# Three unread products around a change of block, and the router's feature products over 128 rows

## The chip, the cores and the metric

The kernel runs on all eight cores of one Trainium2 chip. Each core computes one half (512 rows) of one of four sequences, with nothing passed between cores. The metric is the time of one execution on the device in microseconds (us), that of the slowest core. A core has five engines with instruction queues of their own: TensorE (PE in the profile: matrix products; PEld are its weight loads), VectorE (DVE), ScalarE (ACT), GpSimd (POOL) and SyncE (SP, which here only issues loads and stores). They run side by side and meet at semaphores.

## The reference

Two layers of attention, cross attention and a feed-forward part, all in float32. What matters here is the end of the first layer's attention, its router:

```python
outs = [local_out, mid_out, delta_out, v_direct]        # four branches, 4 heads of 64
feats = []
for o_ in outs:
    feats += [o_.mean(-1), jnp.var(o_, -1, ddof=1)]
for i in range(4):
    for j in range(i + 1, 4):
        feats.append((outs[i] * outs[j]).mean(-1))       # 14 features of 4 heads: 56
router_feat = jnp.concatenate([hidden_states] + feats, -1)   # 256 + 56
h1 = silu(router_feat @ r_w1 + r_b1)                     # 312 -> 624
logits = (h1 @ r_w2 + r_b2).reshape(B, L, H, 4)          # 624 -> 16
p = softmax(logits) * 0.96 + 0.01
mixed = sum(p[..., i:i+1] * outs[i] for i in range(4))   # then two norms and @ Wo
```

## The kernel before

The program is a row of blocks. In each, every engine runs its own list of instructions, and a block begins on all engines only when all five have come to the end of the one before. The order of the work is written out by hand; there is no planner. A core's 512 rows are four tiles of 128 (`NB`).

The block around the first half of the change is the second of `delta_attention`, which computes the delta rule. At its end TensorE also does the router's products on x: `router_x` (L823 to L826) multiplies the 256 input features by one of five strips (`RC`) of `r_w1`, 125 or 124 wide, into a bank of its own, and leaves the sum open (`stop=False`). The last two strips (L893, L894) are TensorE's last work of the block. VectorE meanwhile adds up the features into `F` (L1288), and its last five instructions scale them (L1326 to L1330).

The next block is in `route`. TensorE turns `F` tile by tile (L1413), turns the context (L1418), and adds the feature products to the five open sums (L1423): weights `rw1f` of 56 rows, `fT` streaming. ScalarE copies the turned features to `fT` (L1503) and makes silu of each strip (L1509). The logits are 20 products of 16 columns (L1433). VectorE sums the absolute ternary weights for the next layer (L1557, L1558); a small product on TensorE (L1426) carries that sum across rows. Then VectorE does the softmax in two halves and weighs the four branches of each tile (L1592); TensorE adds the weighed branches up, turned, by streaming the identity (`join`, L1448), and goes on with sums of squares (L1457), scales (L1467) and the output product (L1474). VectorE ends the block with a layer norm (L259).

SyncE has a list of its own in that block: the loads of this and later stages (norm, head and rest loads), a load of 2 MB into `bv` (L1397), the store of a row of position biases that TensorE and ScalarE make in the block (L1400, waits for `b_c`), a wait for that store to land (L1401), and 16 loads that read it back, shifted, as `bias` (L1407). Most DMA issues go through one helper and stand under its line, L201.

In the first block (L367 to L394) SyncE issues nearly all early loads, in the order of its list, and GpSimd five small loads, then fills four buffers with zeros, waits for the small loads, and makes 25 diagonal matrices from them ("taps", L396).

A float32 product of TensorE shows in the trace as two MATMUL records; a transpose as one.

Of the kernel before, what the change touches and what calls it, by code (L numbers as in the profile page):

```python
# [20 lines left out]
ACT = mybir.ActivationFunctionType  # L21
# [51 lines left out]
BLK = 16  # L73
QD = 32
OWN_TAPS = 16
BROW = MEM - 1 + G


# [43 lines left out]
def decoder(nc, A, out):  # L122
    ctx = ExitStack()
    with ctx:
        def sb(name, shape, dt=F32, c=ctx):
            return c.enter_context(nc.sbuf_tensor(name, shape, dt))
# [12 lines left out]

        ident = sb("ident", [P, P])  # L140
        rw1 = sb("rw1", [P, ND, RH])
        rw1f = sb("rw1f", [NF * H, RH])
        rb1 = sb("rb1", [RM, RC])
        rw2 = sb("rw2", [RM, RC, H * NOUT])
        rb2 = sb("rb2", [P, H * NOUT])
# [8 lines left out]
        bk = sb("bk", [P, ND, BANK])  # L154
        ctok, f1, ywkv = gram[0:MEM, 0, :], xwkv[:, :, :].bitcast(BF16), bk

        F = sb("F", [P, NB, NF, H])
        sm = sb("sm", [P, NB, NOUT * H])
        s2_ = sb("s2_", [P, NB, NOUT * H])
        stat = sb("stat", [P, 3, 32])  # L160
# [6 lines left out]
        def chunks(a):  # L167
            return a.rearrange("(c p) n -> p c n", p=P)
# [31 lines left out]
        def load(eng, dst, src, done):  # L200
            eng.dma_start(dst, src, allow_slow_non_contiguous=True).then_inc(done, 16)  # L201

        def tiles(a):
# [8 lines left out]
            (localw[:, :, :], chunks(A["L0_attn_local_w"])), (halves[:, :], A["c_halves"]),  # L212
        ]
        router_loads = [
            (rw1[:, :, :], chunks(A["L0_attn_r_w1"][0:D, :])), (rw1f[:, :], A["L0_attn_r_w1"][D:, :]),
            (rw2[0:RM, 0:RC - 1, :], A["L0_attn_r_w2"][0:RM * (RC - 1), :].rearrange("(c p) n -> p c n", p=RM)),
            (rw2[0:RH - RM * (RC - 1), RC - 1, :], A["L0_attn_r_w2"][RM * (RC - 1):RH, :]),
            (rb1[0:RM, 0:RC - 1], A["L0_attn_r_b1"][0:RM * (RC - 1)].rearrange("(c p) -> p c", p=RM)),
# [94 lines left out]
        def delta_attention(sems):  # L313
# [3 lines left out]
            with st:  # L317
# [3 lines left out]
                def lsem(n):  # L321
                    return sem(n, sems)
# [27 lines left out]
                with sA:  # L350
                    xpT = sb("xpT", [P, ND, G], F32, sA)
                    accq, accs = sb("accq", [P, ND, G], F32, sA), sb("acckv", [P, 2 * ND, 2 * G], F32, sA)
                    rawq, raws = sb("rawq", [P, ND, KQ - 1 + G], F32, sA), sb("rawkv", [P, 2 * ND, KQ - 1 + 2 * G], F32, sA)
                    proj_b, tanh_b, proj, copied, convd, tails, tails_c = (lsem(n) for n in (
                        "proj_beta", "tanh_beta", "proj", "proj_copied", "conv_done", "q_tails", "q_tails_copied"))
                    turns = Turn("x_prefix", xb, xpT, 6, sems), Turn("x_own", xa, xT, 4, sems)
                    betas_at = 2 * (ND + 1)

# [10 lines left out]
                    with nc.Block() as block:  # L369
                        @block.sync  # L370
                        def _(sp):
                            load(sp, ident[:, :], A["c_ident"], ident_in)
                            for b in range(NB):
                                load(sp, xb[:, b, :], A["x"][b * P:(b + 1) * P, :], prefix_in)
                            for i, n in ((1, "L0_attn_Wk"), (2, "L0_attn_Wv")):
                                load(sp, wqkv[:, :, i * D:(i + 1) * D], chunks(A[n]), kv_in)
                            load(sp, xa[:, :, :], tiles(A["x"][G:2 * G, :]), x_in)
                            load(sp, wqkv[:, :, 0:D], chunks(A["L0_attn_Wq"]), q_in)
                            for dst, src in delta_loads + router_loads:
                                load(sp, dst, src, delta_in)  # L380
                            for dst, src in ctx_loads:
                                load(sp, dst, src, ctx_in)

                        @block.gpsimd
                        def _(pool):
                            for dst, src in conv_loads:
                                load(pool, dst, src, conv_in)
                            do = Steps(pool, pool_step, counts)
                            do(pool.memset(S[:, :, :, :], 0.0), lag=1)
                            do(pool.memset(W_pre[:, :, :], 0.0), lag=1)  # L390
                            do(pool.memset(O4[:, :, 2, :], 0.0), lag=1)
                            pool.wait_ge(ident_in, 16)
                            do(pool.memset(T_pre[:, :, :], 0.0), lag=1)
                            pool.wait_ge(conv_in, 16 * len(conv_loads))  # L394
                            for k in range(KM):
                                do(pool.tensor_scalar(tap_of(k), ident[:, :], midw[:, 0, k:k + 1], None, ALU.mult), lag=1)  # L396
# [254 lines left out]
                with nc.Block() as block:  # L651
# [9 lines left out]
                    def _(pe):  # L661
# [161 lines left out]
                        def router_x(m_):  # L823
                            w = min(RM, RH - m_ * RM)
                            for c in range(ND):
                                pe.matmul(PS[0:w, R1_BANKS[m_], :], rw1[:, c, m_ * RM:m_ * RM + w], xT[:, c, :], start=c == 0, stop=False, skip_group_check=True)  # L826
# [65 lines left out]
                                router_x(2)  # L892
                        router_x(3)  # L893
                        router_x(4)  # L894

                    @block.scalar
                    def _(act):
# [435 lines left out]
        def route(retired):  # L1333
# [4 lines left out]
            with st:  # L1338
                def tb(name, shape, dt=F32):
                    return sb(name, shape, dt, st)  # L1340

                fT = tb("fT", [NF * H, G])
                mixT = tb("mixT", [P, ND, G])
                mixsq = tb("mixsq", [P, 2, ND, P])
                h1 = tb("h1", [RM, RC, G])
# [41 lines left out]
                with nc.Block() as block:  # L1387
# [22 lines left out]
                    def _(pe):  # L1410

                        for b in range(NB):
                            m = pe.transpose(PS[0:NF * H, 7, b * P:(b + 1) * P], F[:, b, :, :].rearrange("p f h -> p (f h)"), ident[:, :])  # L1413
                        m.then_inc(ft, 1)

                        pe.wait_ge(ctx_in, 16 * len(ctx_loads))
                        for c in range(ND):
                            m = pe.transpose(PS[:, 5, c * MEM:(c + 1) * MEM], ctok[:, c * P:(c + 1) * P], ident[0:MEM, 0:MEM])  # L1418
                        m.then_inc(c_t, 1)
                        for m_ in range(RC):  # L1420
                            w = min(RM, RH - m_ * RM)
                            pe.wait_ge(ftc, 1)
                            pe.matmul(PS[0:w, R1_BANKS[m_], :], rw1f[:, m_ * RM:m_ * RM + w], fT[:, :], start=False, stop=True, skip_group_check=True).then_inc(r1, 1)  # L1423
# [74 lines left out]
                    @block.scalar  # L1498
                    def _(act):
                        do = Steps(act, act_step, counts)  # L1500
                        table_for(act, do, ACT.Silu)
                        act.wait_ge(ft, 1)
                        do(act.activation(fT[:, :], PS[0:NF * H, 7, :], ACT.Copy), ftc, lag=1)  # L1503
                        act.wait_ge(c_t, 1)
                        do(act.activation(cT[:, :, :].rearrange("p c m -> p (c m)"), PS[:, 5, 0:ND * MEM], ACT.Copy), c_tc, lag=1)
                        for m_ in range(RC):
                            w = min(RM, RH - m_ * RM)
                            act.wait_ge(r1, m_ + 1)
                            do(act.activation(h1[0:w, m_, :], PS[0:w, R1_BANKS[m_], :], ACT.Silu, bias=rb1[0:w, m_:m_ + 1]), r1c)  # L1509
                        table_for(act, do, ACT.Exp)  # L1510
                        for half in range(2):
                            act.wait_ge(lr, half + 1)
                            v = lg[:, half * NB // 2 * H:(half + 1) * NB // 2 * H, :]
                            do(act.activation(v, v, ACT.Exp), ex, lag=1)

                        act.wait_ge(b_p, 1)
                        for n in range(2):
                            w = min(512, BROW - n * 512)
                            do(act.activation(browsb[:, n * 512:n * 512 + w], PS[0:XH, 3 + n, 0:w], ACT.Copy), b_c, lag=1)
                        do(act.activation(far[:, :].rearrange("p (q a r) -> p a q r", q=4, a=2), PS[:, 4, 2 * P:2 * P + XH].rearrange("p (a q r) -> p a q r", a=2, q=4), ACT.Copy), b_c, lag=1)  # L1520
                        act.wait_ge(lift_r, 1)
                        do(act.activation(f2[:, :, :].rearrange("p c n -> p (c n)"), w2f, ACT.Sign, bias=lift[:, 0:1]), lag=1)
                        for b in range(NB):
                            act.wait_ge(mx, b + 1)
                            if b >= 2:
                                act.wait_ge(ms_p, 1)
                            do(act.activation(mixsq[:, b % 2, :, :], PS[:, b, 0:D].rearrange("p (c i) -> p c i", c=ND), ACT.Square), sq_r, lag=1)
                            do(act.activation(mixT[:, :, b * P:(b + 1) * P], PS[:, b, 0:D].rearrange("p (c i) -> p c i", c=ND), ACT.Copy), mt_c, lag=1)

                        act.wait_ge(k_p, 1)  # L1530
                        act.wait_ge(xz, 2)
                        for c in range(ND):
                            at = (ND + c) * MEM
                            for j in range(2):
                                do(act.activation(xk[:, c, j, 0:MEM], PS[:, 5, at:at + MEM], ACT.Copy, scale=headmask[:, j:j + 1]), xk_c, lag=1)
                        act.wait_ge(lift_r, 2)
                        do(act.activation(f1[:, :, :].rearrange("p c n -> p (c n)"), w1f, ACT.Sign, bias=lift[:, 0:1]), lag=1)
# [1186 lines left out]
```

## Time and profile before

| | |
|---|---|
| time, median of 3 timed runs | 490.38 us (489.67 to 491.13) |
| profiled execution: span of the slowest core (core 0) | 488.1 us |
| what lies between the two | 2.3 us |
| TensorE busy | 402.3 us (82%) |
| VectorE busy | 312.6 us (64%) |
| ScalarE busy | 216.4 us (44%) |
| GpSimd busy | 69.1 us (14%) |

No time is listed for the profiled execution other than its span: from its first instruction to its last, on each core. What lies around the span is read off the timed runs. The busy shares are means over a long row of different stages; TensorE's 82% says that it has the most work, not that it sets the time of a given stage. The granted clock is the share of TensorE's 2.4 GHz that the chip let it have; it is 1.00 or 0.50 (1.2 GHz), and a window that holds both shows a value between.

### The profile page before, as it was taken

To read this page: it belongs to the slowest core of one execution; us is meant where nothing else is said; L and a number is where in the kernel's file an instruction comes from. 1 tells how busy PE (TensorE), PEld (TensorE's weight loads), DVE (VectorE), ACT (ScalarE), POOL (GpSimd) and SP (SyncE) were. 2 spreads that over 40 slices of the span, in tenths; PEclk is the share of its full clock that TensorE was granted. 3 is DMA by queue.
4 is the path that set the end of the run, shared out by engine and by line. 5 is a ranking of instruction groups with operands and counts; after the bars stand their busy time and mean duration, and the time that the engine had idled before them with its cause. 6 is when DMAs were issued, how large, how long until landed. Compare 5 with 4: busy or idle time off the path is not lost.

```text
span 488.1 us, 6746 instructions; the slowest of 8 cores (483.7 to 488.1 us)
## 1 busy us (share of the span) xinstructions
PE 402.3 (82%) x2201; PEld 308.5 (63%) x2203; DVE 312.6 (64%) x854; ACT 216.4 (44%) x602; POOL 69.1 (14%) x88
## 2 busy tenths in 40 slices
PE   2994998979889799869798888899999986995850
PEld 1463556869776378754677357588888875874520
DVE  0596894868988854754868988547502435477667
ACT  1566328774733233144765744122222474880200
POOL 7940114421019100001001100000000000001000
PEclk9987999999999755987799999999999898898585
DMA  7730000000023148650000042300000000000001
GB/s 184 168 107 3 0 1 1 1 2 1 1 62 111 31 117 202 99 182 3 3 0 0 16 158 52 121 2 0 1 0 1 0 1 2 0 2 0 1 0 43
DMA packets 22851, 20.51 MB, mean 42 GB/s; under 512 B 10523, under 2 KB 21304, under 8 KB 22304
## 3 DMA queue, kind: packets, MB, share of 16 engines
q1 hardware_dynamic: 22656, 20.04, 15.1%
q0 software_dynamic: 160, 0.04, 0.2%
q8 instruction: 17, 0.28, 0.2%
q14 instruction: 18, 0.15, 0.1%
HBM read 19.51 MB, written 0.56 MB: 41 GB/s over the span
## 4 chain that ended last, share of the span: by engine, by line
PE 34%; DVE 14%; ACT 6%; issue 3%; ACTq 0%; DVEq 0%
PE PS L2177 6%; PE PS L2184 6%; PE PS L1705 5%; PE PS L1687 3%; PE PS L2265 2%; ACT sc L1715 2%; PE PS L2141 2%; PE PS L2642 2%; DVE sc L1751 1%; PE PS L2257 1%; PE PS L301 1%; PE PS L1696 1%; PE PS L1818 1%; PE PS L1980 1%; PE PS L2155 1%
## 5 line engine op out<-in xcount | busy, mean ns | idle before, releaser
L2177 PE MATMUL PS<-bias,bk 128*128 128x256 f32 x128 | 32.8, 381 | 1.5 <-ACT bias L307 1.5
L2184 PE MATMUL PS<-bv,xvw 128*128 128x256 f32 x128 | 32.5, 379 | 0.0
L2218 ACT ACTIVATE xvw<-PS 128x256 f32<-128x256 f32 x32 | 12.3, 384 | 40.8 <-PE PS L2177 40.7
L1715 ACT ACTIVATE sc<-PS,minus_max,rq 128x78 f32<-128x78 f32 x64 | 25.7, 432 | 5.4 <-DVE minus_max L1744 5.3
L2534 POOL TENSOR_TENSOR resid<-xa,bet 128x512 f32<-128x512 f32 x2 | 2.5, 1263 | 176.4 <-DVE xa L259 176.4
L2177 PEld LDWEIGHTS PS<-bias,bk 128*128 128x128 f32 x128 | 24.0, 190 | 5.1 <-ACT bias L307 2.0
L2184 PEld LDWEIGHTS PS<-bv,xvw 128*128 128x128 f32 x128 | 24.3, 190 | 3.4
L1705 PE MATMUL PS<-xvw,pT 128*128 128x256 f32 x80 | 20.9, 417 | 0.2 <-ACT pT L1723 0.2
L1705 PE MATMUL PS<-O,pT 128*128 128x256 f32 x80 | 19.8, 402 | 0.2 <-ACT pT L1723 0.2
L1155 DVE SCALAR_TENSOR_TENSOR branch<-ywq,midw,branch 128x512 f32<-128x512 f32 x24 | 18.6, 774 | 0.3
L1705 PEld LDWEIGHTS PS<-xvw,pT 128*128 128x128 f32 x80 | 16.2, 209 | 3.6 <-issue 1.2
L492 DVE SCALAR_TENSOR_TENSOR acckv<-rawkv,convw,acckv 128x512 f32<-128x512 f32 x24 | 17.7, 808 | 0.6 <-ACT acckv L459 0.5
L1705 PEld LDWEIGHTS PS<-O,pT 128*128 128x128 f32 x80 | 16.0, 205 | 2.6 <-issue 0.4
L2265 PE MATMUL PS<-xT,ywq 128*128 128x256 f32 x64 | 15.3, 387 | 1.5 <-ACT xT L307 1.5
L1715 ACT ACTIVATE sc<-sc,minus_max 128x77 f32<-128x77 f32 x32 | 11.0, 347 | 11.0 <-DVE minus_max L1737 10.9
L1696 PE MATMUL PS<-ident,sc 128*128 128x128 f32 x80 | 11.5, 285 | 5.1 <-DVE sc L1751 5.1
L2227 DVE TENSOR_TENSOR xb<-xa,PS 128x512 f32<-128x512 f32 x2 | 1.4, 688 | 21.9 <-PE PS L2184 21.9
L1687 PE MATMUL PS<-O,hidden 128*128 128x160 f32 x64 | 12.8, 360 | 3.1 <-ACT spare L1718 2.3
L1723 ACT ACTIVATE pT<-PS 128x512 f32<-128x512 f32 (+1 forms) x24 | 11.2, 526 | 9.2 <-PE PS L1696 8.9
L307 ACT ACTIVATE xT<-PS 128x512 f32<-128x512 f32 x8 | 4.8, 597 | 23.5 <-PE PS L301 23.5
L1739 DVE TENSOR_REDUCE score_max<-PS 128x8 f32<-128x624 f32 (+1 forms) x12 | 9.7, 805 | 8.0 <-PE PS L1687 7.9
L692 PE MATMUL PS<-ywq,T_own 128*128 128x512 f32 x32 | 14.5, 595 | 0.0
(482 smaller groups left out, 1037.1 us busy)
## 6 DMA issues: line engine op xcount, KB each, us to landing
bk<-in_L_xattn_Wkv SPq DMA_DIRECT2D x1, 2048.0 KB
bv<-in_L_attn_k SPq DMA_DIRECT2D x1, 2048.0 KB, 12.4
bk<-in_L_attn_kT SPq DMA_DIRECT2D x1, 2048.0 KB, 9.4
bv<-in_L_attn_v SPq DMA_DIRECT2D x1, 2048.0 KB, 10.2
bias<-biasrow SPq DMA_DIRECT2D x16, 77.0 KB, 4.3
ywq<-in_L_ffn_w1T SPq DMA_DIRECT2D x1, 1024.0 KB, 6.9
ywo<-in_L_ffn_w2T SPq DMA_DIRECT2D x1, 1024.0 KB, 9.5
ywq<-in_L_xattn_Wq SPq DMA_DIRECT2D x1, 1024.0 KB, 6.7
```

What stands on the lines that cost most here:

```text
L492: do(dve.scalar_tensor_tensor(acc_of(o, own), raw_of(o, own, k), convw[:, o, k:k + 1], acc_of(o, own), ALU.mult, ALU.add), convd if k == K ...
L692: m = pe.matmul(PS[:, TAP_BANK, :], tap_of(k), window(0, k, KM), start=k == 0, stop=k == KM - 1)
L1155: do(dve.scalar_tensor_tensor(dst, v, by, dst, ALU.mult, ALU.add), br_r if job == len(taps) - 1 else None, lag=0 if same else 1)
L1687: m = pe.matmul(PS[:, bank, first * KP:(first + 2) * KP], lhs, rhs, start=True, stop=True)
L1696: m = pe.transpose(PS[:, 4 + n, k % 4 * P:(k % 4 + 1) * P], sc[:, b % 2, :, :].rearrange("p h m -> p (h m)")[:, k * P:(k + 1) * P], ident[ ...
L1705: m = pe.matmul(PS[:, 7, 0:D], pT[:, k, :], self.valued[:, k, :], start=k == 0, stop=k == KC - 1)
L1715: do(act.activation(sc[:, b % 2, s, 0:self.keys], src, ACT.Exp, bias=nm[:, b % 2, s:s + 1], scale=1.0 if self.rq is None else self.rq[:, b ...
L1723: do(act.activation(pT[:, ks[0]:ks[-1] + 1, :].rearrange("p k i -> p (k i)"), PS[:, 4 + n, 0:len(ks) * P], ACT.Copy), self.copied, lag=1)
L2177: m = pe.matmul(PS[:, 4 + k % 2, 0:W], bk[:, c, n * P:(n + 1) * P], xsT[:, c, half * W:(half + 1) * W], start=c == 0, stop=c == ND - 1)
L2184: m = pe.matmul(PS[:, 6 * half + i, 0:D], gl[:, k % 3, i * P:(i + 1) * P], bv[:, n, :], start=n == 0, stop=n == BC - 1)
L2218: do(act.activation(gl[:, k % 3, :], PS[:, 4 + k % 2, 0:W], ACT.Gelu), b_g)
L2265: m = pe.matmul(PS[:, base + 1 + j % 3, o % 2 * W:(o % 2 + 1) * W], ywq[:, c, o * P:(o + 1) * P], xT[:, c, half * W:(half + 1) * W], start ...
```

## The change

Four things. TensorE gets two products of 512 columns behind its last product of the delta block, and one of 256 columns in the router's block between the turning of the context and the feature products; nobody reads any of the three, and later products write over them. `F`, `fT` and `rw1f` grow from 56 to 128 features, the 72 new ones zero, and the turning of `F`, its copy and the feature products go over all 128 rows. GpSimd gets two fills with zeros ahead of its others, and SyncE waits for the first of them before it issues the loads from `delta_loads` on, as the router's weights are loaded over a part of the zeros.

```diff
+KEEP_ROUTER = 2
-        rw1f = sb("rw1f", [NF * H, RH])
+        rw1f = sb("rw1f", [P, RH])
-        F = sb("F", [P, NB, NF, H])
+        F = sb("F", [P, NB, P // H, H])
-            (rw1[:, :, :], chunks(A["L0_attn_r_w1"][0:D, :])), (rw1f[:, :], A["L0_attn_r_w1"][D:, :]),
+            (rw1[:, :, :], chunks(A["L0_attn_r_w1"][0:D, :])), (rw1f[0:NF * H, :], A["L0_attn_r_w1"][D:, :]),
...
 # first block, SyncE
                             load(sp, wqkv[:, :, 0:D], chunks(A["L0_attn_Wq"]), q_in)
+                            sp.wait_ge(spare_r, 1)
                             for dst, src in delta_loads + router_loads:
 # first block, GpSimd
                             do = Steps(pool, pool_step, counts)
+                            do(pool.memset(rw1f[:, :], 0.0), spare_r, lag=1)
+                            do(pool.memset(F[:, :, NF:P // H, :], 0.0), lag=1)
                             do(pool.memset(S[:, :, :, :], 0.0), lag=1)
 # delta block, end of TensorE's list
                         router_x(3)
                         router_x(4)
+                        for _ in range(KEEP_ROUTER):
+                            pe.matmul(PS[:, 5, :], ident[:, :], xT[:, 0, :], start=True, stop=True)
 # router's block, TensorE
-                            m = pe.transpose(PS[0:NF * H, 7, b * P:(b + 1) * P], F[:, b, :, :].rearrange("p f h -> p (f h)"), ident[:, :])
+                            m = pe.transpose(PS[:, 7, b * P:(b + 1) * P], F[:, b, :, :].rearrange("p f h -> p (f h)"), ident[:, :])
...
                         m.then_inc(c_t, 1)
+                        pe.matmul(PS[:, 6, 0:D], ident[:, :], xT[:, 0, 0:D], start=True, stop=True)
                         for m_ in range(RC):
 # router's block, ScalarE
-                        do(act.activation(fT[:, :], PS[0:NF * H, 7, :], ACT.Copy), ftc, lag=1)
+                        do(act.activation(fT[:, :], PS[:, 7, :], ACT.Copy), ftc, lag=1)
```

## Rows read from the trace of the kernel before

**Rows 1.** The page: span of the slowest core; granted clock in 40 slices.
```profile
span 488.1 us, 6746 instructions; the slowest of 8 cores (483.7 to 488.1 us)
...
PEclk9987999999999755987799999999999898898585
```

**Rows 2.** Windows of core 0: length, busy time (instructions) by engine, clock, DMA.
```profile
166.00:167.00 1.00, 0.56 (x1) 0.49 (x2) 1.00 (x1) 0.57 (x2) 0.00 (x0) 0.50 0.47 94
...
192.00:194.00 2.00, 2.00 (x16) 2.00 (x15) 0.00 (x0) 0.24 (x1) 0.00 (x0) 0.74 1.07 338
```

**Rows 3.** Timeline of TensorE, core 0: start, length, line, out<-in, shapes, count [idle before].
```profile
44.91 3.65 PE L667 MATMUL PS<-ident,kT 128*128 128x128 f32 x16 [7.09 <-PEq L369]
...
159.42 3.65 PE L826 MATMUL PS<-xT,rw 128*125 128x512 f32 x8
165.10 0.60 PE L1413 MATMUL PS<-ident,F 128*56 128x128 f32 x4 [2.03 <-PEq L651]
165.54 0.30 PE L1418 MATMUL PS<-ident,gram 77*128 77x77 f32 x2
166.44 8.89 PE L1423 MATMUL PS<-fT,rw1f 56*125 56x512 f32 x10 [0.61 <-ACT fT L1503]
175.27 0.58 PE L1426 MATMUL PS<-wsum,ones 128*128 128x2 f32 x2
175.71 8.69 PE L1433 MATMUL PS<-rw,h 125*128 125x16 f32 x40
...
186.94 8.51 PE L1448 MATMUL PS<-ident,wO 128*128 128x128 f32 x48
195.29 0.95 PE L1457 MATMUL PS<-msw,mixsq 128*128 128x4 f32 x8
196.10 2.03 PE L1448 MATMUL PS<-ident,wO 128*128 128x128 f32 x16
```

**Rows 4.** Timeline of VectorE, core 0.
```profile
58.72 1.45 DVE L1198 STREAM_TRANSPOSE U<-PS 32x512 f32<-32x512 f32 x2
...
164.36 0.19 DVE L1330 TENSOR_SCALAR F<-s_ 128x64 f32<-128x64 f32 x1
...
182.35 1.22 DVE L1592 TENSOR_TENSOR wO<-O,lg 128x1024 f32<-128x1024 f32 x1
...
208.63 1.38 DVE L259 TENSOR_SCALAR xa<-xb,mv,rstd 128x256 f32<-128x256 f32 x4
```

**Rows 5.** Timeline of SyncE's queue, core 0: loads and stores as they are issued.
```profile
183.07 0.43 SPq L201 DMA_DIRECT2D bv<-in_L_attn_k  x1
187.94 0.96 SPq L1400 DMA_DIRECT2D biasrow<-browsb  x1
195.63 9.25 SPq L1407 DMA_DIRECT2D bias<-biasrow  x16
210.51 0.37 SPq L201 DMA_DIRECT2D ywq<-in_L_xattn_Wq  x1
```

**Rows 6.** Waits of SyncE's queue from 160 to 212 us, core 0, core 2.
```profile
SPq L1387 <- PEq L1387: 5.4, 1, 5.4
...
SPq L1387 <- PEq L1387: 4.9, 1, 4.9
```

**Rows 7.** Timeline of GpSimd, core 0.
```profile
5.04 1.82 POOL L389 MEMSET S<- 128x2048 f32 x1
...
12.80 10.29 POOL L396 TENSOR_SCALAR T_own<-ident,midw 128x128 f32<-128x128 f32 x16 [2.41 <-DMA midw<-in_L_attn_mid_w]
```

**Rows 8.** DMA issues: size, us from issue to landing.
```profile
bv<-in_L_attn_k SPq DMA_DIRECT2D x1, 2048.0 KB, 12.4
```

**Rows 9.** Window of core 0 at the end of TensorE's first transposes.
```profile
49.00:50.00 1.00, 1.00 (x7) 1.00 (x7) 0.86 (x6) 1.00 (x4) 0.00 (x0) 0.66 0.00 0
```

**Rows 10.** Windows at the start of the next block, core 0, then core 2.
```profile
210.54:213.50 2.96, 2.95 (x11) 2.54 (x12) 1.73 (x3) 1.19 (x2) 0.14 (x1) 0.50 0.12 25
...
208.98:215.23 6.25, 6.25 (x19) 5.12 (x20) 1.73 (x3) 1.79 (x3) 0.14 (x1) 0.50 0.85 279
```

More of the change, by code:

```diff
@@ L353, in delta_attention @@
                     rawq, raws = sb("rawq", [P, ND, KQ - 1 + G], F32, sA), sb("rawkv", [P, 2 * ND, KQ - 1 + 2 * G], F32, sA)
-                    proj_b, tanh_b, proj, copied, convd, tails, tails_c = (lsem(n) for n in (
-                        "proj_beta", "tanh_beta", "proj", "proj_copied", "conv_done", "q_tails", "q_tails_copied"))
+                    proj_b, tanh_b, proj, copied, convd, tails, tails_c, spare_r = (lsem(n) for n in (
+                        "proj_beta", "tanh_beta", "proj", "proj_copied", "conv_done", "q_tails", "q_tails_copied", "spare_rows_zeroed"))
                     turns = Turn("x_prefix", xb, xpT, 6, sems), Turn("x_own", xa, xT, 4, sems)
@@ L1340, in tb @@
                     return sb(name, shape, dt, st)
-                fT = tb("fT", [NF * H, G])
+                fT = tb("fT", [P, G])
                 mixT = tb("mixT", [P, ND, G])
```

## The prediction

> **What bounds the kernel now.** Read the page first: its row of the granted clock, in tenths of full speed, has two slices at 5 (12.2 us each, from 171 to 195 us), and others as low only in the last tenth [rows 1]. Then the windows of core 0, the slowest core: the clock is 0.50 in the microsecond from 166 (1.2 of 2.4 GHz), and back only inside the stretch from 192 to 194, where the mean is 0.74 [rows 2]. So some 27 us of the router run at half clock. The timeline of TensorE shows what preceded the fall. The last products on x end at 159.42 + 3.65 = 163.07; the next instruction, the turning of the features, starts at 165.10, after 2.03 idle; and the feature products start at 166.44, after another 0.61 [rows 3]. VectorE's timeline shows whom the block change waited for: its last feature ends at 164.36 + 0.19 = 164.55, half a microsecond before the new block [rows 4]. Behind the fall, TensorE is the chain: 10 records of the feature products (two to a product) in 8.89, 40 records of logits in 8.69, then the bias table, then the weighing products from 186.94; none of the rows behind 166.44 has an idle time in front of it [rows 3].
>
> Then ask what else must be done before this block can end. VectorE ends the block at 208.63 + 1.38 = 210.01 [rows 4], and SyncE's next load goes out at 210.51, so a change of block takes 0.50. SyncE's own work in the block ends at 195.63 + 9.25 = 204.88 [rows 5]. The waits of its queue say how long it stood at the block's end: 5.4 us on core 0, 4.9 on core 2 [rows 6]. That is all that this block can be shortened by while SyncE's work stays where it is.
>
> **The change, part by part.** *Two unread products behind the last product on x.* Four records of 512 columns; eight such took 3.65 at full clock [rows 3], 0.456 each, so 1.82. TensorE ends at 163.07 + 1.82 = 164.89 in place of 163.07. VectorE covers 164.55 − 163.07 = 1.48; the block changes 0.34 later, and SyncE's whole list moves by as much.
>
> *The third product*, 256 columns: about two half records, 0.46. It stands where TensorE waits 0.61 for ScalarE's copy of the turned features [rows 3], so nothing. At half clock it would be 0.91 and the feature products would start 0.3 later.
>
> *128 rows.* The same ten records with the same 512 columns, four transposes with wider weights, a copy with as many elements in a row. Sixteen 128 by 128 transposes at half clock took 3.65, 0.23 each, 0.11 at full; the four now take 0.60 [rows 3]. I take nothing for these.
>
> *The two fills on GpSimd, and SyncE's wait for the first.* 624 and 288 elements in a row; 2048 took 1.82, so 0.55 and 0.26. GpSimd later stands 2.41 for a load before its taps [rows 7], which hides 0.81; without that cover the taps would be 0.81 late. SyncE, past its early loads, is held until 5.04 + 0.55 = 5.6 us, and the loads queued behind (masks, router and context weights) are first needed by VectorE's solve at 58.72 [rows 4]. No cost.
>
> *The clock.* That is the gain. Between 163.07 and 166.78 TensorE now has 1.82 + 0.60 + 0.30 + 0.46 of work where it had 0.90, and behind that ten full-height records. I take it that the clock does not fall there. Then the ten records take 10 × 0.456 = 4.56 in place of 8.89: they run from 166.44 + 0.34 = 166.78 to 171.34, where they ended before the row at 175.27. That is 3.9 earlier.
>
> What comes next is less sure, as 40 records of 16 columns leave TensorE mostly loading weights, and nothing in the diff holds the clock there. Bounds: the eight records at 195.29 (full clock, 128 weights, 4 columns) took 0.95, so 40 take 4.75; at half clock they took 8.69. The bias table took 186.94 − 184.40 = 2.54 at half, 1.27 at full. With 0.44 for the small product in front, TensorE is ready to weigh at 171.34 + 0.44 + 4.75 + 1.27 = 177.80 or at 183.01 [rows 3]. VectorE's first weighed tile ended at 182.35 + 1.22 = 183.57, 8.30 behind the row at 175.27, so it comes at 179.64 [rows 4]. Weighing starts at 179.64 at best, 183.01 at worst, against 186.94. From there to the row at 195.29 it took 8.35, mostly at half clock; at full clock throughout 48 records at 2.03/16 would take 6.1, at half 12.2. I keep 8.35, as here too it would start cold. From 195.29 to the end 210.01 it is 14.72. The computing part of the block so ends at 179.64 + 8.35 + 14.72 = 202.71, at 206.08 with cold logits, and not before 200.5. (With the weighing at half clock throughout it would be 209.9; the trace has the clock back within the weighing, so I take 206.1 as the late end.)
>
> What is late next is SyncE. Its list of loads is issued without a wait up to the 2 MB load at 183.07 [rows 5], which landed 12.4 later, at 195.5 [rows 8]. The store of the bias row, sent at 187.94, landed when that did, and only then were the 16 bias loads sent. An earlier store (183.8 in place of 187.94) lands behind the same 2 MB. So SyncE ends at 204.88 + 0.34 = 205.22 whatever TensorE does, and the next block starts at 205.72, not at 210.51: 4.8 us earlier. Of the 7.3 that the computing part gains, 2.5 go into waiting for SyncE.
>
> Against the profiled execution's own span of 488.1 this is 483.3. The timed runs' median, 490.38, is 2.3 above the span; I leave those 2.3 as they are: **485.6 us**. The cores lie between 483.7 and 488.1 [rows 1], and core 2, with half a microsecond less slack in SyncE than core 0, is not the last; so core 0 should stay the slowest.
>
> **Rivals.** *A, the clock falls all the same.* The products are too few, or the zero rows do not count as work. Price: 0.34 for the block change and up to 0.3 for the third product, 491.0, a touch slower and within what can be told. For it: 56-row products back to back for 8.89 did not bring the clock back. Against: the weighing products did, while they streamed the identity, in which 127 of 128 values of a column are zero [rows 2, 3].
>
> The Trainium skill has a rule that speaks for A: "TensorE: Matmul & The Clock Gate", section "Part 4: PE-mode transpose", says that transposes do not count as a busy TensorE in the same way, so the features' and the context's turning would hold nothing. By it the time would be A's 491.0. The trace disagrees: from 44.91 TensorE did nothing but transposes, at half clock, and the clock rose in the microsecond from 49 [rows 3, 9].
>
> *B, SyncE comes free as well.* If the 2 MB load or the bias loads finish earlier once the engines are done sooner, the computing end holds: 202.71 + 0.50, 7.3 earlier, 483.1, and 480.9 at its bound. Against: nothing in SyncE's list ahead of the store waits for an engine.
>
> *C, the gain is partly given back.* TensorE now idles before the next block, from about 200 to 205.7. In the next block the half clock lasted 2.96 us on core 0 and 6.25 on core 2 [rows 10]; 3.3 more of it costs 1.6. Together with cold logits (0.9): 488.1.
>
> *D, slower.* The same mechanism, repeated: every later low stretch shifts against the work. Each costs up to 1.6, so three eat the 4.8, and with four the time is 485.6 + 6.4 = 492.0. For it: the page's clock row has lower slices at about 225, 240, 410 and 455 [rows 1]. Against: cores 0 and 2 differ by such a shift, and all spans still lie within 4.4 us.
>
> **How the numbers follow.** Forecast 0.67, B 0.09, C 0.10, A 0.09, D 0.05. A measurement of this kernel can tell about 0.3%, 1.5 us. Forecast, B and C are faster by more: 0.86. A is the same: 0.09. D is slower: 0.05. The range runs from B's side, 482.3, past C at 488.1, to 488.3; A and D, 0.14, lie outside.
>
> **What would show it.** Granted clock 1.00 from 160 to past 171; feature products in about 4.6; the weighing products from 180 to 183; SyncE's wait at the block's end near zero, and everyone else's 2 to 3 us there; bias loads at the old times. A clock of 0.50 at 167 proves A; bias loads sent before 194 prove B; an equal block start with a longer rest proves C or D.

## The result, and the profile after

The changed kernel takes 486.62 us in the median (484.35 to 487.23), against 490.73 for the kernel before in the same comparison. The ratio is 0.9917, with a 95% interval from 0.989 to 0.9945: faster by about 4 us. The forecast was 485.6, which is 1.0 us too low; the measured time lies inside the forecast range.

The page of after: the span, now set by core 4, and the granted clock in 40 slices.

```profile
span 485.0 us, 6761 instructions; the slowest of 8 cores (479.1 to 485.0 us)
...
PEclk9987999999999979768799999999999898898585
```

Against [rows 1] the two slices at 5 behind 171 us have become 9 and 7. The timeline of TensorE on core 4 (start, length, line, tiles, shapes, count, idle before) answers to [rows 3]:

```profile
163.09 1.88 PE L900 MATMUL PS<-xT,ident 128*128 128x512 f32 x4
165.28 0.63 PE L1419 MATMUL PS<-ident,F 128*128 128x128 f32 x4 [0.32 <-PEq L655]
...
165.88 0.64 PE L1426 MATMUL PS<-xT,ident 128*128 128x256 f32 x2
166.66 4.56 PE L1430 MATMUL PS<-fT,rw1f 128*125 128x512 f32 x10
171.05 0.28 PE L1433 MATMUL PS<-wsum,ones 128*128 128x2 f32 x2
171.19 4.62 PE L1440 MATMUL PS<-rw,h 125*128 125x16 f32 x40
175.74 1.71 PE L1446 MATMUL PS<-onehot,relb 32*16 32x512 f32 x4
...
179.10 7.48 PE L1455 MATMUL PS<-ident,wO 128*128 128x128 f32 x48 [1.12 <-DVE wO L1599]
186.42 0.95 PE L1464 MATMUL PS<-msw,mixsq 128*128 128x4 f32 x8
...
207.82 1.94 PE L302 MATMUL PS<-ident,xa 128*128 128x128 f32 x8 [9.65 <-PEq L1393]
```

The ten records of the feature products take 4.56 in place of 8.89, the 40 of the logits 4.62 in place of 8.69. The weighing now waits 1.12 for VectorE, where nothing stood idle before. Only two other cores look like this one in the logits. On the remaining five the logits take 5.95 to 6.27, and the weighing waits for nobody; core 0 is one of them:

```profile
170.61 5.96 PE L1440 MATMUL PS<-rw,h 125*128 125x16 f32 x40
```

And behind the block's last product the hole has grown to 9.65 on core 4. In the kernel before it was 3.51 (core 0):

```profile
210.55 1.94 PE L301 MATMUL PS<-ident,xa 128*128 128x128 f32 x8 [3.51 <-PEq L1387]
```

Windows of core 4 (length, busy time of PE, PEld, DVE, ACT and POOL, granted clock, DMA share, GB/s), to be read beside [rows 2]:

```profile
166.00:171.00 5.00, 4.86 (x13) 2.10 (x13) 4.20 (x2) 3.40 (x6) 0.76 (x1) 1.00 0.34 75
...
174.00:176.00 2.00, 2.00 (x18) 1.81 (x18) 2.00 (x3) 0.00 (x0) 0.00 (x0) 1.00 0.49 91
176.00:179.00 3.00, 1.98 (x6) 0.75 (x4) 2.36 (x9) 0.23 (x1) 0.00 (x0) 0.53 1.07 381
179.00:183.00 4.00, 3.90 (x18) 3.90 (x19) 3.76 (x11) 2.88 (x6) 0.00 (x0) 0.50 0.17 19
183.00:186.00 3.00, 3.00 (x29) 3.00 (x29) 1.03 (x1) 1.30 (x4) 0.00 (x0) 0.99 0.16 40
```

On this core the clock stays at 2.4 GHz (1.00) through the feature products and the logits and falls to 1.2 GHz at about 176, behind the 40 records of 16 columns. On the five cores with longer logits it falls inside them. Half clock lasts 7 us here (10 on those five) where it had lasted some 27. VectorE of core 4 shows the block's two ends ([rows 4]):

```profile
164.54 0.20 DVE L1336 TENSOR_SCALAR F<-s_ 128x64 f32<-128x64 f32 x1
...
199.77 1.38 DVE L260 TENSOR_SCALAR xa<-xb,mv,rstd 128x256 f32<-128x256 f32 x4
207.82 0.23 DVE L2547 CAST identb<-ident 128x128 bf16<-128x128 f32 x1 [6.67 <-PEq L1393]
```

The computing part ends at 201.15, but the next block starts at 207.82. Who is late is seen in SyncE's queue on core 4, first what it issues, then what it waited for, then how long its transfers took to land ([rows 5, 6, 8]):

```profile
183.26 0.43 SPq L202 DMA_DIRECT2D bv<-in_L_attn_k  x1
183.74 8.64 SPq L1406 DMA_DIRECT2D biasrow<-browsb  x1
198.46 8.91 SPq L1413 DMA_DIRECT2D bias<-biasrow  x16
207.78 1.27 SPq L202 DMA_DIRECT2D ywq<-in_L_xattn_Wq  x1
```

```profile
SPq L1413 <- DMA biasrow<-browsb: 6.1, 1, 6.1
SPq L1393 <- PEq L1393: 0.2, 1, 0.2
```

```profile
bv<-in_L_attn_k SPq DMA_DIRECT2D x1, 2048.0 KB, 15.0
...
biasrow<-browsb SPq DMA_DIRECT2D x1, 36.8 KB, 14.7
```

The store of the bias row in the kernel before, core 0, for comparison:

```profile
biasrow<-browsb SPq DMA_DIRECT2D x1, 36.8 KB, 7.7
```

SyncE's wait at the block's end (L1393) was 5.4 and 4.9 us; it is 0.2, on this core as on all others. The 36.8 KB store of the bias row lands 0.2 us behind the 2 MB load issued just ahead of it (183.74 + 14.7 against 183.26 + 15.0), and only then do the 16 bias loads go out. It was so in the kernel before as well, where the store went out 4.9 us behind the load ([rows 5]: 187.94 + 7.7 against 183.07 + 12.4, again 0.2). In both kernels the store lands when the load has landed, however long ago it was sent itself. The Trainium skill, "DMA: Bandwidth & Descriptors", section "Queues, rings and completion order", says that a completion is signalled only after every earlier write of the same DMA engine has landed; the 0.2 us here, and the runs below with the load moved, agree.

All eight cores go the same way, as this table shows. Each figure is the median over the cores of one profiled execution, in us from the first turn of the router's block on that core (the row of L1413 before, L1419 after); smallest and largest in brackets.

| | weighing starts | computing ends | SyncE's last bias load sent | next block starts | next block to the end |
|---|---|---|---|---|---|
| before | 21.84 | 44.84 | 39.29 (38.2–40.2) | 45.39 (44.2–45.4) | 277.6 |
| after | 14.39 | 36.84 | 39.68 (37.6–42.1) | 40.09 (38.0–42.5) | 277.3 |

### The profile page after: what moved, and what is told of

It reads as the page before. It is cut to its first block, busy times and chain, and to the rows that moved or that the text cites. A ratio compares the mean times of both kernels' runs of the same rounds, so it can differ in the third digit from the quotient of the medians.

```text
span 485.0 us, 6761 instructions; the slowest of 8 cores (479.1 to 485.0 us)
## 1 busy us (share of the span) xinstructions
PE 393.9 (81%) x2207; PEld 302.8 (62%) x2209; DVE 312.7 (64%) x854; ACT 216.3 (45%) x602; POOL 70.3 (14%) x90
## 3 DMA queue, kind: packets, MB, share of 16 engines
q1 hardware_dynamic: 22656, 20.04, 13.9%
## 4 chain that ended last, share of the span: by engine, by line
PE 34%; DVE 14%; ACT 6%; issue 3%; ACTq 0%; DVEq 0%
PE PS L2184 6%; PE PS L2191 6%; PE PS L1712 5%; PE PS L1694 3%; PE PS L2272 2%; ACT sc L1722 2%; PE PS L2148 2%; PE PS L2649 2%; DVE sc L1758 1%; PE PS L2264 1%; PE PS L302 1%; PE PS L1825 1%; PE PS L1703 1%; PE PS L1987 1%; PE PS L2162 1%
## 5 line engine op out<-in xcount | busy, mean ns | idle before, releaser
L302 PE MATMUL PS<-ident,xa 128*128 128x128 f32 x24 | 4.9, 350 | 14.1 <-PEq L1393 9.6
L1694 PE MATMUL PS<-O,hidden 128*128 128x160 f32 x64 | 12.6, 357 | 3.1 <-ACT spare L1725 2.3
```

Source lines behind the costliest of these rows:

```text
L302: m = pe.transpose(PS[:, self.banks[half], (c * HALF + i) * P:(c * HALF + i + 1) * P], self.src[:, b, c * P:(c + 1) * P], ident[:, :])
L1694: m = pe.matmul(PS[:, bank, first * KP:(first + 2) * KP], lhs, rhs, start=True, stop=True)
```

## The experiments

**The same kernel again.** No edit.

> The changed kernel itself, beside the three that follow. Expected: 0.990 to 0.993 of the kernel before, and at the end of the router's block SyncE's wait near zero on every core.

Measured: 0.9902 (0.9852 to 0.9952). Spans by core were 475.1 to 483.1, the next block started 36.7 to 40.6 us behind the router's start, and another core was the slowest. The gain repeats; which core is last does not. SyncE's wait at the block's end is 0.2 on every core, as expected.

**Is SyncE the new bound?** The 2 MB load is moved behind the bias loads; its first reader, the gram products, comes at 281.1 us on core 0 and at 284.2 on core 4 of the changed kernel.

```
-    load(sp, bv[:, :, :], chunks(A["L1_attn_k"]), gram_in)
     sp.wait_ge(b_c, 3)
     ...  (store of the bias row, 16 bias loads)
+    load(sp, bv[:, :, :], chunks(A["L1_attn_k"]), gram_in)
```

> The changed kernel, with SyncE's 2 MB load of bv moved behind the 16 bias loads. Theory (SyncE ends the router's block, and its end hangs on the landing of that load): the store of the bias row lands some 2 us after its issue, the bias loads are sent from about 185 to 194 us in place of 195 to 204, SyncE waits several us at the block's end, the computing part ends the block at about 201.2 + 0.5, and the time falls by a further 3 to 5 us, to 482 to 484. Rival (something else ends the block at the same time, or the load only moves its cost): block start and time within 0.3% of the changed kernel, 486.6.

Measured: 0.9847 (0.9818 to 0.9876), and 0.9816 (0.9766 to 0.9867) in a second comparison on another chip:

> The changed kernel with the 2 MB load behind the bias loads, once more, as the partner of the next run on the same chip. Theory: 0.982 to 0.987 of the kernel before.

SyncE's queue on core 4 of the second run, and its waits:

```profile
183.29 0.43 SPq L1404 DMA_DIRECT2D biasrow<-browsb  x1
186.42 8.76 SPq L1411 DMA_DIRECT2D bias<-biasrow  x16
195.23 0.47 SPq L202 DMA_DIRECT2D bv<-in_L_attn_k  x1
203.70 0.37 SPq L202 DMA_DIRECT2D ywq<-in_L_xattn_Wq  x1
```

```profile
SPq L1393 <- PEq L1393: 7.8, 1, 7.8
SPq L1411 <- DMA biasrow<-browsb: 2.7, 1, 2.7
```

The store now lands 3.1 us after its issue in place of 14.7 (3.0 to 7.2 over the cores, in place of 11.5 to 14.7), SyncE waits 7.8 us at the block's end again, and the next block starts 0.54 us behind the computing part (medians 36.82 and 37.36). So it was the store's wait behind the load that held back the rest of the gain. In the median core the next block starts 2.7 us earlier than in the changed kernel (37.36 against 40.09), of the 8.0 that the changed kernel with the load moved gains on the kernel before (45.39). In the times a gain of 0.8 to 1.0% becomes one of 1.5 to 1.8%. These ratios come from different chips, so it is only a rough figure that about half of the gain was lost to the wait. Whether the load held the store by its place in the queue or by its traffic is not told apart, as the edit takes both out of the store's way.

**The same edit without the change.**

> The kernel before, with the same move of the 2 MB load alone. Theory (before, the computing part ended the block 5 us behind SyncE): the block still starts its successor at about 210.5, and the time stays within 0.3% of 490.7. Rival (the load costs by itself, by its traffic or by what it delays): faster by 2 us or more.

Measured: 1.0011 (0.9987 to 1.0036). The waits of SyncE's queue on core 2:

```profile
SPq L1387 <- PEq L1387: 10.8, 1, 10.8
...
SPq L1405 <- DMA biasrow<-browsb: 1.3, 1, 1.3
```

SyncE is free 6 us earlier and only waits longer (10.8 in place of 4.9): in the kernel before, the order of its queue cost nothing that the times show. It became a cost when TensorE got faster.

**The padding alone.** The three unread products are left out; 128 rows stay. (The clock's rows are read from its partner below, with the load moved as well.)

```
-    for _ in range(KEEP_ROUTER):
-        pe.matmul(PS[:, 5, :], ident[:, :], xT[:, 0, :], start=True, stop=True)
     ...
-    pe.matmul(PS[:, 6, 0:D], ident[:, :], xT[:, 0, 0:D], start=True, stop=True)
```

> The changed kernel without its three unread products: 128 rows with 72 zero rows remain. Theory (the pause at the block change lets the clock fall, and zero rows count as work): the clock falls at about 165.5 as before, comes back during the feature products or just behind them, these take 6 to 8.5 us, and the time is 486.5 to 488.5, as SyncE's end hides what is lost. Rival (zero rows do not count as work): 8.9 us at half clock, the clock back at 193, the time of the kernel before, 490.7.

> The 2 MB load behind the bias loads, 128 rows, and none of the three products. Theory (the clock falls at the block change and the full-height feature products bring it back in 5 to 7 us; SyncE's end no longer hides what that costs): feature products 6.2 to 7.7 us, block end 1 to 2 us later than with the products, time 0.987 to 0.990 of before. Rival (the products are worth nothing beside the 128 rows): as the changed kernel with the load moved, 0.985.

Measured: 0.9933 (0.9907 to 0.9959) with the load in its place, 0.9875 (0.9817 to 0.9934) with it moved. TensorE of core 4 in the second, and windows of it:

```profile
165.59 7.53 PE L1427 MATMUL PS<-fT,rw1f 128*125 128x512 f32 x10 [0.55 <-ACT fT L1507]
...
173.09 4.62 PE L1437 MATMUL PS<-rw,h 125*128 125x16 f32 x40
```

```profile
165.00:166.00 1.00, 0.45 (x2) 0.41 (x2) 1.00 (x1) 0.73 (x2) 0.00 (x0) 0.50 0.30 45
...
170.00:171.00 1.00, 1.00 (x3) 0.47 (x2) 0.00 (x0) 0.15 (x1) 0.82 (x1) 0.50 0.10 8
171.00:172.00 1.00, 1.00 (x3) 0.39 (x2) 0.00 (x0) 0.69 (x1) 0.00 (x0) 0.70 0.30 18
172.00:173.00 1.00, 1.00 (x5) 0.42 (x3) 0.00 (x0) 0.65 (x1) 0.00 (x0) 1.00 0.93 216
```

The clock falls at the block change as in the kernel before, but comes back inside the feature products. They take 6.25 us on six cores, where the clock fell 1.8 to 2.2 us behind the block's start and was back at 5.2 to 5.6, and 7.5 and 7.6 on the other two, where it fell at 0.6 and 0.7 and was back at 7.4 and 7.6. The 56-row products of the kernel before, in the same place, never brought it back. On seven cores it fell at 0.4 to 0.6 and they took 8.89 [rows 3]; on the eighth it fell at 2.1 and they took 8.15; on all eight it came back only at 26.0 to 27.9, in the weighing. Compared at the same time of the fall, the products over 128 rows are shorter by 1.9 us (6.25 against 8.15, late fall) and by 1.3 (7.6 against 8.89, early fall). Why the fall has two times was not tested. As the 72 rows that the two kernels differ by are zeros, rows of zeros count as work here, and the rival that they don't falls. The expected block end, 1 to 2 us later than with the products, missed: it is 0.6 later in the median (37.97 against 37.36).

**The products alone.** The kernel before with the three unread products; 56 rows.

> The kernel before with the three unread products alone: the feature products stay at 56 rows. Theory (the products carry the clock over the block change, and the height matters only for how long it stays): feature products at full clock, 4.6 us, the clock falling some 3 us earlier in the logits than with 128 rows, the weighing 2 to 3 us later, hidden behind SyncE: 486.5 to 487.5. Rival (56 rows cannot hold the clock): it falls inside the feature products, these take 6 to 8 us, and the time is 488 to 490.7.

> The 2 MB load behind the bias loads, the three unread products, and feature products over 56 rows. Theory (the products alone carry the clock, and the height of the feature products is worth nothing): block end within 0.5 us of the changed kernel with the load moved, time 0.984 to 0.987 of before. Rival (the 128 rows matter once SyncE no longer hides it): 2 us slower than that, 0.989.

Measured: 0.9903 (0.9881 to 0.9925), and with the load moved 0.9858 (0.9825 to 0.989). TensorE of core 2 in the first, then its clock:

```profile
166.56 4.55 PE L1427 MATMUL PS<-fT,rw1f 56*125 56x512 f32 x10
...
171.29 6.16 PE L1437 MATMUL PS<-rw,h 125*128 125x16 f32 x40
```

```profile
167.00:171.00 4.00, 4.00 (x10) 1.47 (x8) 3.13 (x2) 2.71 (x4) 0.39 (x1) 1.00 0.40 89
171.00:173.00 2.00, 2.00 (x19) 1.96 (x18) 1.15 (x7) 1.81 (x3) 0.77 (x1) 1.00 0.12 12
...
174.00:176.00 2.00, 2.00 (x12) 2.00 (x12) 2.00 (x3) 0.00 (x0) 0.00 (x0) 0.52 1.06 225
```

The 56-row products run at full clock too once it has been held across the block change: 4.55 us. What the height adds is a later fall, on some cores. Measured from the block's start, the clock falls at 7.4 to 9.0 us in these two runs, at 8.6 to 10.9 in the changed kernel. The logits take 6.1 to 7.4 us here; with 128 rows they took 4.62 on three cores and 5.95 to 6.27 on five. So the fall comes earlier by less than the expected 3 us, and the weighing starts 0.35 us later in the median (14.74 against 14.39), not 2 to 3. While SyncE ends the block even that is covered: the next block starts at 40.08 in the median, as in the changed kernel (40.09). With the load moved it is not: the computing part ended at 38.61 in the median in place of 36.82, so the expectation that the two would lie within half a microsecond missed, and the rival's 2 us later came near. In the times the two are still not told apart (0.9858 against 0.9816 and 0.9847 on other chips).

Each half of the change alone thus gives most of the gain. With the load moved, the computing part ends at 43.63 us behind the block's start without either (44.84 in the kernel before), at 38.61 with the products alone, at 37.43 with the 128 rows alone and at 36.82 with both. What the second half adds is too small for the times to show.

**Three more unread products at the block's end**, so that the next block starts at full clock, on top of the moved load:

```
+    for _ in range(3):
+        pe.matmul(PS[:, 7, :], ident[:, :], xT[:, 0, :], start=True, stop=True)
```

> The changed kernel with the 2 MB load moved, and three more unread products of 512 columns at the end of TensorE's list in the router's block, so that TensorE does not idle for 3.5 us ahead of the next block. Theory (half clock at the start of the next block costs what its row says, up to 1.6 us): clock 1.00 at the next block's start, its first bias addition 7.0 us or less after the start in place of 8.2, time 1 to 1.6 us under that with the load alone moved, 0.981 to 0.983. Rival (a later low stretch takes it back, as between cores of the kernel before, where the stage ended 27.4 us after its start either way): the addition comes earlier and the stage ends as before, 0.985.

> The same kernel with three more unread products at the end of TensorE's list of the router's block. Theory that the products keep the clock at full at the next block's start and that this reaches the end: 0.978 to 0.983 of the kernel before, 1 to 2 us under its partner. Rival that the next block's later waits swallow the gain (only 0.7 us of 2.2 was left at its stage's end in the earlier run): within 1 us of its partner.

Measured: 0.9785 (0.9738 to 0.9832) alone, but beside its partner on one chip 0.9815 (0.9765 to 0.9865) against 0.9816. The start of the next block on core 0, the partner first:

```profile
203.00:206.00 3.00, 3.00 (x11) 2.52 (x11) 1.54 (x3) 1.20 (x2) 0.00 (x0) 0.50 1.00 303
```

```profile
199.50:202.00 2.50, 2.25 (x14) 1.89 (x14) 1.62 (x3) 1.19 (x2) 0.03 (x1) 1.00 0.97 284
...
208.00:211.00 3.00, 2.97 (x14) 1.73 (x14) 0.96 (x2) 2.94 (x18) 0.00 (x0) 0.50 0.99 286
```

And the waits of VectorE there (total, times, longest), again the partner first. L1742 and L1744 are the bias addition, L1869 and L1871 copies of later products of TensorE:

```profile
DVE sc L1742 <- PE PS L1694: 6.6, 1, 6.6
DVE xvw L1869 <- PE PS L2649: 5.3, 5, 2.5
```

```profile
DVE xvw L1871 <- PE PS L2651: 6.8, 5, 3.8
DVE sc L1744 <- PE PS L1696: 4.2, 1, 4.2
```

The clock was held, and the first bias addition came 2.3 us earlier (5.92 us behind the block's start in place of 8.18, medians over the cores). But on core 0 the clock then fell from 208.0 to 214.4, over the products of L2651; its partner had a fall there too, but a shorter one (215.7 to 218.6). The waits for these products grew by 1.5 us. At the end of the block's fourth bias addition 0.7 us were left (26.3 against 27.0), and the times of the pair are not told apart. The rival held. The lower ratio of the first run can't be put down to the edit: it had no partner on its chip, and its interval reaches 0.9832. So the last step that the times show is the moved load, some 1.5 to 1.8% under the kernel before.

## Why the prediction was right, and where it was not

*What bounded the kernel.* Half clock behind the router's block change, and 5 us of slack in SyncE behind that: both as read (SyncE waited 4.9 to 6.9 us over the eight cores). The products alone, at 0.9903, and the rows alone, at 0.9933, show the first, and the moved load, on the kernel before and after, the second.

*Block change 0.34 later:* missed, at 0. On every core of every run, with the products and without, TensorE's first turn starts 0.55 us behind the end of VectorE's last feature. With the products TensorE's own end lies only 0.31 to 0.32 ahead of that turn, and so some 0.23 behind VectorE's end. The profile models the ends of products, and a difference of a third of a microsecond between such an end and VectorE's was no delay here. Whether the modelled end lies late, or TensorE's queue is through before its last product is, no run tells apart.

*Third product, the turn over 128 rows, the fills:* nothing, as taken. From the first turn to the feature products it is 1.38 us (166.66 − 165.28) where it was 1.34; the fills took 0.64 and 0.36 (estimated 0.55 and 0.26), and GpSimd's idle time ahead of its taps shrank from 2.41 to 0.89 on core 0.

*The clock holds, feature products 4.56:* 4.56 on all cores. A's 491.0 did not come: the clock did not fall over the turning of the features and the context.

*Cold or warm logits:* near the early bound, but as such on three cores only. There they took 4.62 (4.75 reckoned), the clock fell only after them, and the weighing waited for VectorE and started 13.82 us behind the block's start. On the other five the clock fell inside the logits, they took 5.95 to 6.27, and the weighing started at 14.4 to 14.7, behind TensorE's own work. The median of 14.39 lies close to the forecast (179.64 − 165.44 = 14.20; 17.57 with cold logits), but on most cores not by the wait that was reckoned.

*Computing part:* forecast at 37.27 (202.71 − 165.44), measured 36.84. The term kept at 8.35, weighing to sums, was mis-sized: 7.32 on core 4 (186.42 − 179.10) and 7.2 to 7.7 over the cores, since the clock came back sooner. SyncE hid it.

*SyncE is late next:* so it was. In the median core its last bias load was sent at 39.68, forecast 39.78 (205.22 − 165.44); the next block started at 40.09, forecast 40.28; the median span fell from 486.45 to 481.61, by 4.84 where 4.8 were forecast.

*Core 0 stays the slowest, SyncE at its old time on each core:* this is the step that failed. The landing of the 2 MB load was taken as 12.4 from one core. Before, it took 11.5 to 12.6 over the eight cores, and the block did not wait for the spread, since the computing part ended the block (44.2 to 45.4). Now SyncE ends it. The landing took 11.8 to 15.0, median 13.4, and spreads the blocks over 38.0 to 42.5. The time is that of the slowest core: core 4, whose load took 15.0, 2.6 more than assumed, so that its next block started 2.3 later than the forecast (42.54 against 40.28). The slowest span therefore fell by 3.1 where the median core gained 4.84. Which core is last changes from one execution to the next: 4, 5, 4 and 1 in the four of the result. In the timed runs the shortfall was less: 4.1 us gained (490.73 to 486.62; 3.8 from the 490.38 that the forecast set out from), 4.8 forecast. That the load also became slower is seen again in the repeat (10.9 to 13.9, median 13.0). Why was not tested and stays open.

*2.3 around the span:* luck. The 2.3 set the span of one execution against the median time of others. In the four executions of the result, whose span and time are both known, the difference is 1.7 to 1.9. The span of the profiled one was 485.0 where 483.3 were forecast, 1.7 more; this term gave 0.5 of it back.

*Rivals.* A is out by the clock. B (SyncE comes free) is out in the median, though on core 5 SyncE's list did end early (37.6) and its bias loads went out from 192.9, before the 194 named as B's sign. Even there the next block started 0.4 behind that list (38.0), and 2.3 behind the computing part (35.7). C and D ask for a longer rest behind the next block's start; it was 277.3 against 277.6. The next block did start at half clock for its first 6 us on core 4, as [rows 10] had it on core 2, and that cost nothing new.

## What to carry to other kernels

Before you shorten one engine's part of a block, read what every other queue still has to do at its end: its slack is the ceiling of the gain, and it should be taken over all cores, as the slowest one's landing sets the time. A small transfer that someone waits for belongs ahead of a bulk load on the same queue, but moving it paid here only once that queue was what the block waited for. Preventing a fall of the clock paid ahead of a stretch of wide products; in both places it only came later, and in the one other place that was tried, the start of the next block, most of the gain went with it.

## What the runs showed of the hardware that was not expected

Rows of zeros brought the clock back: five products (ten records) over 128 rows, 72 of them zero, did it within their 6.25 to 7.6 us, where 56 rows did not in 8.15 to 8.89. Yet 56 rows are enough to keep it up: 4.55 us at 1.00.

The granted clock is not only 1.00 or 0.50. A third level showed on cores 4 to 7 of the first run with the load moved, from 319 us, for 4 to 8 us at a time; on these cores the next block and all behind it took 279.0 to 281.3 us, where the other four took 276.8 to 277.4. It is not the change's: the kernel before with the load moved, on the same chip, shows it on the same cores. Two windows of core 4 of the first run:

```profile
320.00:323.00 3.00, 2.93 (x14) 2.23 (x12) 2.73 (x10) 0.00 (x0) 0.00 (x0) 0.81 0.01 3
326.00:335.00 9.00, 9.00 (x46) 7.92 (x45) 4.20 (x17) 1.92 (x5) 0.00 (x0) 1.00 0.00 0
```

The Trainium skill, "TensorE: Matmul & The Clock Gate", section "Part 1: The HAM clock gate (the "warmup" mystery)", knows such a level, 13/16, as a limit on current when three or more cores of a die run dense products. The 0.81 fits it. The Trainium skill also says there that the level holds while the load lasts; that does not fit, as the second window is just as dense at 1.00, and the same core went from 0.81 (341 to 347 us) to 1.00 (347.5 to 353) with TensorE busy throughout.
